# SP moves more index columns row by row in a two-layer graph network

### What is the reference?

```python
h = maximum(layernorm(x), 0)
# layer 0: R = relu(edge_weight @ w1 + b1) @ w2 + b2;  Y = spherical_harmonics(edge_attr_3)
x = x + zeros.at[dst].add(messages(R, Y, h[src]))
h = maximum(layernorm(x), 0)
# layer 1: e = leaky_relu(a_src[src] + a_dst[dst] + b);  att = softmax of e over the edges of one src
x = x + mean_over_heads(segment_sum(att * hp[dst], src)) + bias
```

### Which lines change?

SP moves three columns of the second stage instead of two, the last dst column of seven chunks of layer 1, and the last column of x. The indices of these columns go through a DRAM tensor into one partition each, and are loaded into registers 16 (or 6) at a time. Waits and counts follow.

```diff
@@ -40,7 +40,11 @@
 RECORD = 8
 DMA = 16
 LANES = 5
-SP_COLS = 2
+SP_LOAD = 16
+X_LOAD = 6
+SP_PIECES = ((0, 10), (10, 20), (20, 64))
+SP_COLS = 3
+SP_CHUNKS = (3,5,7,9,11,12,13,)
 GATHERED = DMA * GROUP
 
 
@@ -142,7 +146,12 @@
 
 def x_landed(n):
 
-    return GATHERED * (n // LANES + 1)
+    return GATHERED * (n // LANES + 1) - (DMA if n == CHUNKS - 1 else 0)
+
+
+def x_total(k):
+
+    return GATHERED * lane_chunks(k) - (DMA if k == (CHUNKS - 1) % LANES else 0)
 
 
 def s_landed(k, chunks):
@@ -152,7 +161,8 @@
 
 def l_landed(n):
 
-    return GATHERED * lane_chunks(n % LANES) + 2 * GATHERED * (n // LANES + 1)
+    by_sp = sum(m in SP_CHUNKS for m in range(n % LANES, n + 1, LANES))
+    return x_total(n % LANES) + 2 * GATHERED * (n // LANES + 1) - DMA * by_sp
 
 
 def sort_slots():
@@ -417,7 +429,9 @@
         masked, joined, summed_up = ([sem(f"{n}{k}") for k in range(2)] for n in ("masked", "joined", "summed_up"))
         ended, ends_turned, chained, carried = map(sem, ("ended", "ends_turned", "chained", "carried"))
         carry_out = [sem("carry_out0"), sem("carry_out1")]
-        singles_out = sem("singles_out")
+        singles_x, singles_out, sp_idx_out, sp_idx_in = map(
+            sem, ("singles_x", "singles_out", "sp_idx_out", "sp_idx_in"))
+        singles_in = [sem("singles_in0"), sem("singles_in1")]
         rows_ready = sem("rows_ready")
         scattered = [sem(f"scattered{k}") for k in range(LANES)]
         sorting, sorted_out, srcorder_in, idx_ready = map(
@@ -571,31 +585,51 @@
                 sp.dma_start(node_rows(nodes1, m), tile_rows(paired, m).rearrange("p r two f -> p r (two f)")
                              ).then_inc(tile_out[m % 2], DMA)
 
+            def sp_indices(first, columns, there):
+
+                for k, column in enumerate(columns, first):
+                    sp.dma_start(sp_idx_dram[k].rearrange("(p o) -> p o", o=1), column).then_inc(sp_idx_out, DMA)
+                end = first + len(columns)
+                sp.wait_ge(sp_idx_out, DMA * end)
+                sp.dma_start(sp_idx[first:end], sp_idx_dram[first:end]).then_inc(sp_idx_in, DMA)
+                sp.wait_ge(sp_idx_in, DMA * there)
+
+            def sp_rows(k, first, end, most, move, load=SP_LOAD):
+                for p in range(first, end, load):
+                    _, at = nc.values_load_multi_w_load_instructions(
+                        sp_idx[k:k + 1, p:min(p + load, end)], engines=[mybir.EngineType.SP],
+                        min_val=0, max_val=most,
+                        skip_runtime_bounds_check_because="the vector engine computes them from node numbers")
+                    for q, row in enumerate(at):
+                        move(p + q, row)
+
             for n in range(2):
                 dist_load(n)
             sp.dma_start(halves1[2 * NODES:].rearrange("(a b) d -> a (b d)", b=32),
                          x[0:SLOTS + P].rearrange("(a b) d -> a (b d)", b=32)).then_inc(dumps_in, DMA)
             sp.wait_ge(zeroed, 1)
             pair_load(0)
+            sp.wait_ge(idx_src_ready, 1)
+            sp_indices(0, [idx_src[:, COLS - 1:COLS]], 1)
             for n in range(2, CHUNKS):
                 dist_load(n)
                 for m in range(len(TILES)):
                     if m // 4 + 2 == n:
                         if m + 1 < len(TILES):
                             pair_load(m + 1)
+                        if m * X_LOAD < P:
+                            sp_rows(0, m * X_LOAD, min((m + 1) * X_LOAD, P), NODES - 1, lambda p, row: sp.dma_start(
+                                x_src[p:p + 1, COLS - 1], x[bass.ds(row, 1)]).then_inc(singles_x, DMA), X_LOAD)
                         pair_store(m)
 
+            sp_indices(1, [idx_dst[:, GROUP - 1 - k:GROUP - k] for k in range(SP_COLS)], 2)
             for b in range(2):
                 sp.wait_ge(tile_out[b], DMA * len(TILES) // 2)
             sp.wait_ge(dumps_in, DMA)
             sp.wait_ge(rows_ready, 1)
-            for p in range(P):
-                _, at = nc.values_load_multi_w_load_instructions(
-                    idx_dst[p:p + 1, GROUP - SP_COLS:GROUP], engines=[mybir.EngineType.SP], min_val=0, max_val=2 * NODES + SLOTS - 1,
-                    skip_runtime_bounds_check_because="the vector engine computes them from node numbers below NODES")
-                for k, row in enumerate(at):
-                    c = GROUP - SP_COLS + k
-                    sp.dma_start(halves1[bass.ds(row, 1)], rows[p:p + 1, c]).then_inc(singles_out, DMA)
+            for k in range(SP_COLS):
+                sp_rows(1 + k, 0, P, 2 * NODES + SLOTS - 1, lambda p, row: sp.dma_start(
+                    halves1[bass.ds(row, 1)], rows[p:p + 1, GROUP - 1 - k]).then_inc(singles_out, DMA))
 
             sp.wait_ge(sorting, SORT_STEPS)
             sorted_pairs(sorted_out, srcorder_in, key_ext[:], pay[:])
@@ -615,10 +649,28 @@
             for k in range(LANES):
                 sp.wait_ge(scattered[k], s_landed(k, lane_chunks(k)))
             fill_load(0)
+            sp.wait_ge(idx_ready, 3)
+            sp_indices(1 + SP_COLS, [idx_dst_s[:, (n + 1) * GROUP - 1:(n + 1) * GROUP] for n in SP_CHUNKS], 3)
+
+            def sp_gather(n, first, end):
+                if n in SP_CHUNKS:
+                    if first == 0 and n >= 2:
+                        sp.wait_ge(l_joined, n - 1)
+                    sp_rows(1 + SP_COLS + SP_CHUNKS.index(n), first, end, NODES, lambda p, row: sp.dma_start(
+                        lring[p:p + 1, n % 2, 2 * GROUP - 1], nodes1[bass.ds(row, 1)]).then_inc(singles_in[SP_CHUNKS.index(n) % 2], DMA))
+
             for m in range(len(TILES)):
                 if m + 1 < len(TILES):
                     fill_load(m + 1)
                 fill_store(m)
+                n, (first, end) = m // FILL_TILES + 1, SP_PIECES[m % FILL_TILES]
+                if n <= len(TILES) // FILL_TILES:
+                    sp_gather(n, P // 2 + first, P // 2 + end)
+                    sp_gather(n + 1, first, end)
+            n = len(TILES) // FILL_TILES + 1
+            sp_gather(n, P // 2, P)
+            for n in range(n + 1, CHUNKS):
+                sp_gather(n, 0, P)
             for b in range(2):
                 sp.wait_ge(fill_out[b], DMA * len(TILES) // 2)
                 sp.wait_ge(state_out[b], DMA * CHUNKS // 2)
@@ -685,7 +737,7 @@
             for n in range(1, CHUNKS):
                 if n >= LANES:
                     pool.wait_ge(gathered[n % LANES], x_landed(n - LANES))
-                for c in range(n * GROUP, (n + 1) * GROUP):
+                for c in range(n * GROUP, min((n + 1) * GROUP, COLS - 1)):
                     gather_x(c, gathered[n % LANES])
 
 
@@ -714,7 +766,7 @@
                 if n >= 2:
                     pool.wait_ge(l_joined, n - 1)
                 for k, idx in enumerate((idx_src, idx_dst_s)):
-                    for t in range(GROUP):
+                    for t in range(GROUP - (k == 1 and n in SP_CHUNKS)):
                         c = n * GROUP + t
                         pool.indirect_dma_start(lring[:, b, k * GROUP + t], None, nodes1,
                                                 bass.IndirectOffsetOnAxis(ap=idx[:, c:c + 1], axis=0)
@@ -791,6 +843,8 @@
                 b = n % 2
                 if first == 0:
                     act.wait_ge(gathered[n % LANES], x_landed(n))
+                    if n == CHUNKS - 1:
+                        act.wait_ge(singles_x, DMA * P)
                     if n >= 2:
                         act.wait_ge(squared, n - 1)
                 for t in range(first, end):
@@ -1441,7 +1495,7 @@
             dve.wait_ge(srcorder_in, 2 * DMA)
             key = key_ext[:, 1:COLS + 1]
             for k in range(LANES):
-                dve.wait_ge(gathered[k], GATHERED * lane_chunks(k))
+                dve.wait_ge(gathered[k], x_total(k))
             dve.tensor_copy(idx_src[:], key).then_inc(idx_ready, 1)
             dve.tensor_copy(idx_dst_s[:], pay[:]).then_inc(idx_ready, 1)
             segments(key_ext, same[:], last[:], opened[:])
@@ -1487,6 +1541,9 @@
 
             def normalize(n, b):
                 dve.wait_ge(gathered[n % LANES], l_landed(n))
+                if n in SP_CHUNKS:
+                    k = SP_CHUNKS.index(n)
+                    dve.wait_ge(singles_in[k % 2], DMA * P * (k // 2 + 1))
                 dve.tensor_reduce(joined_rows, lring[:, b].rearrange("p s (two f) -> p s f two", two=2), AX.X, ALU.add
                                   ).then_inc(l_joined, 1)
                 dve.wait_ge(l_joined, n + 1)
```

More of the change, by code:

```diff
@@ L191, in graph_layers @@
         dist_row = nc.dram_tensor("dist_row", [COLS, P], F32).ap()
+        sp_idx_dram = nc.dram_tensor("sp_idx_dram", [1 + SP_COLS + len(SP_CHUNKS), P], I32).ap()
         states = nc.dram_tensor("states", [SLOTS, STATE], F32).ap()
@@ L325, in graph_layers @@
         idx_out = sb("idx_out", [P, COLS], I32)
+        sp_idx = sb("sp_idx", [1 + SP_COLS + len(SP_CHUNKS), P], I32)
```

### What did one profiled run look like?

How to read it: one execution, slowest core, us unless ns; L and a number is a source line. 1 busy time by engine, 2 the same in 40 slices (tenths; PEclk the granted TensorE clock), 3 DMA queues, 4 the chain that set the end, 5 groups by cost and what they waited for, 6 DMA issues and landing times.

```text
span 1252.6 us, 11418 instructions
## 1 busy us (share of the span) xinstructions
PE 539.1 (43%) x2732; PEld 453.2 (36%) x2732; DVE 828.5 (66%) x1957; ACT 413.1 (33%) x1375; POOL 943.8 (75%) x992
## 2 busy tenths in 40 slices
PE   0699999999941110014434333444222412130000
PEld 0388887788830000014434333444222412130000
DVE  7879997999979997068898889865362433610000
ACT  3757765877413332012222222333021220200000
POOL 7777777777777777777777777777777777777776
PEclk9999997999985555555555555555555555555555
DMA  6999999210000001245555665421201102010000
GB/s 173 210 246 252 236 236 241 59 42 16 14 14 14 14 13 28 91 134 187 175 183 181 208 192 195 155 65 48 59 18 53 55 18 58 13 43 11 12 11 11
DMA packets 149932, 124.72 MB, mean 100 GB/s; under 512 B 120308, under 2 KB 131221, under 8 KB 143652
## 3 DMA queue, kind: packets, MB, share of 16 engines
q1 hardware_dynamic: 116052, 87.99, 23.7%
q0 software_dynamic: 31504, 22.24, 9.0%
q10 hardware_dynamic: 2304, 13.72, 2.6%
HBM read 65.38 MB, written 62.09 MB: 102 GB/s over the span
## 4 chain that ended last, share of the span: by engine, by line
POOL 46%; issue 15%; POOLq 0%
POOL arena L719 30%; POOL out_dram L727 15%; POOL halves L704 1%; POOLq L178 0%; POOL end_state L745 0%; POOL out_dram L749 0%; POOLq L724 0%; POOLq L731 0%; POOLq L711 0%; POOLq L744 0%; POOLq L737 0%
## 5 line engine op out<-in xcount | busy, mean ns | idle before, releaser
L727 POOL DMA_INDIRECT out_dram<-rows,idx_out x196 | 190.8, 973 | 59.7 <-issue 59.7
L704 POOL DMA_INDIRECT halves<-rows,idx_dst x194 | 190.2, 980 | 59.2 <-issue 58.9
L719 POOL DMA_INDIRECT arena<-halves,idx_src x196 | 185.3, 946 | 61.5 <-issue 61.5
L719 POOL DMA_INDIRECT arena<-halves,idx_dst_s x196 | 185.0, 944 | 59.7 <-issue 59.7
L646 POOL DMA_INDIRECT rows<-in_x_dram,idx_src x182 | 173.8, 955 | 55.5 <-issue 55.5
L972 PE MATMUL psM<-w2p,arena 65*128 65x384 f32 x392 | 174.4, 532 | 28.6 <-ACT arena L807 17.9
L983 PEld LDWEIGHTS psR<-prods,ident 128*128 128x128 f32 x896 | 128.3, 201 | 42.8 <-DVE prods L1280 5.1
L1063 PE MATMUL psR<-ident,hd 128*128 128x128 f32 x112 | 30.9, 432 | 227.4 <-DVE hd L1547 227.4
L983 PE MATMUL psR<-prods,ident 128*128 128x112 f32 x896 | 127.2, 283 | 3.0 <-DVE prods L1280 3.0
L1490 DVE TENSOR_REDUCE arena<-arena 128x896 f32<-128x1792 f32 x14 | 28.5, 2033 | 145.5 <-DMA arena<-halves,idx_dst_s 145.5
L1063 PEld LDWEIGHTS psR<-ident,hd 128*128 128x128 f32 x112 | 22.7, 240 | 228.9 <-DVE hd L1547 228.9
(11 more groups left out here) (237 smaller groups left out, 1494.1 us busy)
## 6 DMA issues: line engine op xcount, KB each, us to landing
halves<-paired SPq DMA_DIRECT2D x24, 1024.0 KB, 7.0
paired<-halves SPq DMA_DIRECT2D x24, 1024.0 KB, 8.0
states<-hd ACTq DMA_DIRECT2D x14, 952.0 KB, 3.9
paired<-in_x_dram SPq DMA_DIRECT2D x24, 512.0 KB
out_dram<-prods SPq DMA_DIRECT2D x24, 512.0 KB, 3.1
arena<-dist_row SPq DMA_DIRECT2D x14, 448.0 KB
halves<-rows SPq DMA_DIRECT2D x256, 0.1 KB
halves<-in_x_dram SPq DMA_DIRECT2D x1, 3152.0 KB
```

The lines of the kernel that those rows point to most:

```text
L704: pool.indirect_dma_start(halves1, bass.IndirectOffsetOnAxis(ap=idx_dst[:, c:c + 1], axis=0), rows[:, c], None).then_inc(scattered[n % LAN ...
L719: pool.indirect_dma_start(lring[:, b, k * GROUP + t], None, nodes1, bass.IndirectOffsetOnAxis(ap=idx[:, c:c + 1], axis=0)).then_inc(gather ...
L727: pool.indirect_dma_start(out, bass.IndirectOffsetOnAxis(ap=idx_out[:, c:c + 1], axis=0), rows[:, c], None, bounds_check=bound, oob_is_err ...
```

### What were the times without the change?

| | before |
|---|---|
| median of 3 runs | 1255.71 us |
| the profiled execution: its own time | 1254.44 us |
| its span | 1252.6 us |
| POOL busy | 943.8 us (75%), 992 instructions |
| DVE busy | 828.5 us (66%) |
| PE busy | 539.1 us (43%) |
| ACT busy | 413.1 us (33%) |
| DMA, busy tenths of the first 9 slices of 40 | 6 9 9 9 9 9 9 2 1 |
| chain of waits by engine | POOL 46%, issue 15% |

### Faster or slower?

New time over old: 1.0743, so slower.

| | before | after |
|---|---|---|
| median | 1254.7 us (4 runs) | 1348.66 us (4 runs, 1345.14 to 1350.19) |
| ratio | | 1.0743, 95% interval 1.0717 to 1.0769 |
| span of the profiled execution | 1252.6 us | 1346.6 us |
| POOL busy | 943.8 us | 934.7 us |
| first indirect transfer of stage 2 | 250.80 us | 272.81 us |

The account below looks back on a forecast made before the run. The prediction took POOL, issuing indirect transfers one after another, to bound the kernel. Nine columns less and the table loop's loss beyond the slack summed to 1255.7 - 11.3 + (17 - 1.2) = 1260 us, range 1244 to 1285.

Parts of the forecast that it names:

- The sign: Whole kernel: slower, chance 0.52, against faster 0.36 and within 0.2% 0.12.
- A column less on POOL saves 1.25 us: POOL's indirect transfers: nine columns taken away, 9 x 1.25 = 11.3 us, all on the path that sets the end.
- A row of SP costs 0.35 to 0.5 us: SP's row transfers: loading 16 indices at once brings 0.82 us per row down to 0.35 to 0.5 us.
- Layer 1's path has 1.2 us of slack: Start of layer 1: with POOL 2.5 us earlier, VectorE's chain to idx_out keeps some 1.2 us of slack.
- Every microsecond that the table loop loses passes on: SP's table loop: VectorE's chain hangs on it through the distances, so each microsecond lost there passes on.
- The table loop loses 4 us for the indices and 0.3 to 1 us per tile, 17 us in all: SP's table loop: index round trip about 4 us, plus 0.6 us likely per tile, 22 times: 4 + 13 = 17 us.
- The seven columns of layer 1 give 8.8 us, since a column takes 50 us of 70 to 100: Layer 1: POOL saves 8.8 us on seven columns; SP needs about 50 us per column, with 70 to 100 us available.

### Why the time rose by 94 us where 4 us were forecast

The forecast was slower, 1260 us in a range of 1244 to 1285 us. The sign was right; the size was not, and the range missed.

**The main cause.** SP is one stream of instructions in order, and two of its loops feed the engines on the path: the table loop, which loads and stores the tiles of the table and hands out the distances of each chunk between them, and the fill loop in layer 1, which loads and stores the tiles that fill `out`. The rows of the change take SP's time inside both. In the table loop they cost 48 us: with x's column alone back on POOL the kernel took 1300.5 us instead of 1348.7 us (one run). In layer 1 they cost 52 us: with the seven columns alone back on POOL it took 1296.5 us (one run). With x's column on POOL and SP's columns of layer 1 only behind the last fill tile it took 1250.5 us, ratio to before 0.9955 (0.9939 to 0.9972).

**A column less on POOL saves 1.25 us.** Right. Four columns less, without a loop in the way, brought 5.5 us.

**A row of SP costs 0.35 to 0.5 us.** Right for stage 2, at the upper edge: 384 rows took 189.3 us, 0.49 us each. They ended before the sort did and cost nothing. Wrong for the fill loop of layer 1, where a row cost 0.59 us.

**Layer 1's path has 1.2 us of slack.** Wrong, a small step. It was read from idx_out, ready at 500.1 us; what POOL waits for is the count that idx_dst_s completes, begun at 495.60 us in VectorE's timeline of before. The sort came 51.7 us late and layer 1 started 44.4 us late, so 7.3 us were free, counted from the kernel before; the 1.2 us were counted from a POOL that is 2.5 us earlier, and on that count it was 4.8 us.

**Every microsecond that the table loop loses passes on.** Right. The distances of chunk 8 were issued 51.9 us later, and the sort ended 51.7 us later.

**The table loop loses 4 us for the indices and 0.3 to 1 us per tile, 17 us in all.** The mechanism was right, the term mis-sized by three. Measured: 9.1 us ahead of the loop (its first load at 44.97 instead of 35.85 us) and 42.8 us in the loop, 1.9 us per tile. Ahead of the loop the transfer of the 128 indices stood right behind a 3.1 MB copy into the table's tail and the first tile's load; its issue alone took 14.5 us, and SP then waited 6.6 us for it to land. Which of the two held it was not tested. The estimate let most of the rows hide behind the load's transfer. They do not: a tile's period is the time from its load to the end of the store's issue, plus about 4 us until the store has landed, and the rows lengthened the first part from 3.3 to 5.4 us (means of 22 tiles). With six transfers of fixed rows, without index load and register work, the loop lost 24.9 us, so 1.1 us per tile is the issue alone. With the rows behind the store the loop still lost 31 us and the kernel took 1293.7 us (with layer 1's columns on POOL, against 1296.5 us with the rows ahead of the store): SP then needed 5.9 us between the store's issue and the next load, where the landing takes 4. The estimate also took every row's issue at 0.25 us; in the changed kernel the first row of a tile had a median of 1.0 us and took up to 2.4 us.

The Trainium skill, "DMA: Bandwidth & Descriptors", section "Latency and other measured facts", puts the floor of a register load (`tensor_load`) at about 600 ns. The trace agrees: the shortest load of six indices took 0.74 us, and one of 16 had a median of 1.23 us in stage 2.

**The seven columns of layer 1 give 8.8 us, since a column takes 50 us of 70 to 100.** Wrong, and the larger miss, in two ways. First, the cost: in the fill stage a column took 75 to 76 us of SP, not 50 (at the 0.49 us of stage 2 it would be 63 us), since 35 index loads had a median of 1.78 us and the longest took 4.12 us. With the six fill tiles SP had 82 us of its own work for two chunks, where the other engines had needed 70. At these costs no order of SP's work would have kept the pace of before. Second, the order, which the comparison left out. In the fill stage VectorE's next tile needs a load that stands behind SP's rows, and SP's next piece stands behind a store that needs VectorE's tile. The last 44 of a column's 128 rows begin only after the chunk's last fill store (686.49 us) and end 25 us later, where VectorE wanted the chunk after some 9 us. It waited 17.13 us there, and two chunks took some 92.5 us instead of 70. The ring of two chunks lets POOL run on for a while, then it waits too: 59 us in all, the last 18 us of them for the fill to end.

Which of VectorE's two waits carries it? Both. With SP's rows for chunks 3, 5, 7 and 9 sent to spare memory and those columns gathered by POOL, two chunks took 84 to 86 us and the kernel 1279.7 us. Against 1250.5 us without those rows, 29 us are the price of SP being busy in the fill loop: its own work for two chunks, 80 to 82 us, again exceeded 70. The rest, 1300.5 + 5.0 (POOL's four columns of 1.25 us) - 1279.7 = 26 us, came with VectorE's wait for the rows. That split is one run each. Cutting the 64 rows of a chunk into 21, 21 and 22 instead of 10, 10 and 44 made the kernel 39 us slower (1339.8 against 1300.5 us, x's column on POOL in both, one run each). Two chunks took 102.9 instead of 92.5 us, and the index loads alone took 12 us more of SP in them (32.1 against 19.8 us). Whether a piece that is longer than the gap between two fill tiles costs anything beyond that, the run does not separate. Whether another place in SP's order, or another engine's queue for the fill, would keep the gain of the four fill chunks was not tried.

### What carries over to other kernels?

An engine that mostly waits is not free: before work is put between its instructions, ask what stands behind that place in its order, and who waits for it. Take its cost from where it will run (a row cost 0.49 us in stage 2 and 0.59 us between the fill tiles), add it to what the engine already does there (82 us against 70), and compare it with the gap at that very place too (here 4 us beside a tile's landing), not only with a budget over the whole stage. Where no loop of SP's stood behind the rows, in chunks 11 to 13 of layer 1 and in stage 2, four columns brought 5.5 us.

### What did the runs show of the hardware?

Loading indices 16 at a time from one partition made a row on SP cost 0.49 us instead of 0.82 us, but in the fill stage the median of 35 index loads of 10 to 16 numbers was 1.78 us and the longest, of 10 numbers, took 4.12 us, against 1.23 us and 1.30 us in stage 2. With pieces of 21 and 22 rows the longest took 5.4 us. In the table loop a load of six numbers had a median of 1.05 us ahead of a tile's store; with the rows behind the store it had 2.06 us and took up to 3.3 us. What lengthens these loads was not tested.

Right behind a large transfer an issue can hold SP: six fixed rows right behind a tile's load took 3.76 us to issue, and the store's issue in the same place took 2.90 us before; issued 4 to 5 us after the load, behind the rows, the same store took 0.37 us. So leaving out the index load saved less than its time: the first row was issued 0.04 us after the tile's load instead of 1.2 us or more, the register work between rows was gone too, and a tile became only 0.8 us shorter.
